# A macaron block (expert layer, attention, expert layer): order of the routing, of the slot loads and of six row maxima

## The edit

- Layer 1's routing: `turns` (`ZT`, `LG`, `BD`) of batch 0 come first; then, for each batch n, the LN (`BZ`) and the turns of batch n + 1 are put between the parts of batch n's routing. `KEYS` moves from behind batch 1 into batch 3's routing, the table of pass 0 (`TB`) and the count of pass 1 (`CNT`) move ahead of the shared halves.
- SP's queue, layer 1: the pads of pass 1 go between tiles 11 and 12 of pass 0 instead of behind tile 19. In both layers the four result loads of a pass alternate with the loads of two tiles each instead of preceding twelve tiles. Layer 2's pads stay where they were.
- Table of pass 1: three steps per tile, not two. Layer 1, pass 1: `CB` of the four groups every other tile from the 7th on; `MOM`, `LN`, `Z`, `YT`, `PROJ` one to four tiles earlier; `Z` and `YT` one tile apart, not two.
- Six of the `M` (four of tile 0, two of tile 1 of the first unit) move beside the last six tiles. They take the two ring banks in place of the three others; `claim`, `use_of` and the new `freed_of` count them. DVE frees them with `m_freed`.
- Layer 2: the shared halves start directly behind batch 7's LN. Its turns, routing steps, `EX`, `POS` and scatters, the `RECIP` of the last attention group, `POST`, and the moments of batch 8 are spread over halves 1 to 11; LN, turns and routing of batch 8 over tiles 0 to 9, its scatters over tiles 10 to 13, the last table over tiles 10 to 14. `first_tiles` (first `WG`, `WD`, `TU`) come beside half 10. Each `SC` ahead of the tiles is paced by the half before it. `CF` every other tile.

```diff
-        first += [("IDS",)]
+        first += [("IDS",)] + turns(0)
         for n in range(FIRST_BATCHES):
-            first += (spread_z(n) if n else []) + turns(n) + route_of(n, R0) + [("EX", n), ("POS", n)] + route_of(n, R1)
-            first += scatters(n) if n == 0 else [("CNT", 0), ("KEYS",)] if n == 1 else []
-        first += [("KV",)] + tabulate_of(0, TB) + scatters(1) + [("CNT", 1)]
+            z, t = (spread_z(n + 1), turns(n + 1, False)) if n + 1 < FIRST_BATCHES else ([], [])
+            first += route_of(n, R0) + z[:GT] + ([("KEYS",)] if n == 3 else []) + [("EX", n)] + z[GT:] + t[:2] + [("POS", n)] + t[2:]
+            first += ([("BD", 0, g) for g in BATCHES[n + 1][1]] if t else []) + route_of(n, R1)
+            first += scatters(0) if n == 0 else [("CNT", 0)] if n == 1 else tabulate_of(0, TB) if n == 2 else [("CNT", 1)]
+        first += [("KV",)] + scatters(1)
...
-        beside = {("T", G): sc[G:G + 1] + tb[2 * G:2 * G + 2] for G in range(2 * NT)}
-        for G, evs in ((NT + 7, [("CB", 0)]), (NT + 8, [("CB", 1)] + [("MOM", 0, t) for t in range(GT)] + [("LN", 0)]), (NT + 9, [("CB", 2)]),
-                       (NT + 10, [("CB", 3)]), (NT + 11, [("Z", 0)]), (NT + 13, [("YT", 0)]), (NT + 15, [("PROJ", 0)]), (NT + 16, [("PROJ", 1)])):
+        beside = {("T", G): sc[G:G + 1] + tb[3 * G:3 * G + 3] for G in range(2 * NT)}
...
+        early_m = maxima(0) + maxima(1)[:2]
+        E = len(early_m)
+        for G, evs in ((NT + 6, [("CB", 0)] + [("MOM", 0, t) for t in range(GT)]), (NT + 7, [("LN", 0)]), (NT + 8, [("CB", 1)]), (NT + 9, [("Z", 0)]),
+                       (NT + 10, [("YT", 0), ("CB", 2)]), (NT + 12, [("PROJ", 0), ("CB", 3)]), (NT + 14, early_m[:1]), (NT + 15, early_m[1:2]),
+                       (NT + 16, early_m[2:3] + [("PROJ", 1)]), (NT + 17, early_m[3:4]), (NT + 18, early_m[4:5]), (NT + 19, early_m[5:6])):
...
-        second = late + [("BR", m), ("BR2", m)] + spread_z(m) + turns(m, False) + [("RECIP", NG - 1)] + route_of(m, R0) + [("EX", m)] + [("BD", 1, g) for g in BATCHES[m][1]]
-        second += [("POS", m)]
-        chain = {("H", 1, 0): route_of(m, R1) + scatters(m)[:4], ("H", 1, 7): [("POST", NG - 1)] + moments(1, BATCHES[n][1]) + variance_of(n) + [("BR", n), ("BR2", n)] + scatters(m)[4:],
-                 ("H", 1, 9): spread_z(n) + turns(n), ("H", 1, 11): route_of(n, R0) + [("EX", n), ("POS", n)] + route_of(n, R1) + [("CNT", 3)]}
-        second += steps(halves(1, 0, 12), chain) + first_tiles(1)
+        second = late + [("BR", m), ("BR2", m)] + spread_z(m)
+        r_m, r_n, sc, tb = route_of(m, R1), route_of(n, R1), scatters(m), tabulate_of(3, TB)
+        chain = {("H", 1, 1): turns(m), ("H", 1, 2): [("RECIP", NG - 1)], ("H", 1, 3): route_of(m, 8), ("H", 1, 4): route_of(m, R0 - 8),
+                 ("H", 1, 5): [("EX", m), ("POS", m)], ("H", 1, 6): r_m[:6], ("H", 1, 7): r_m[6:] + sc[0:1], ("H", 1, 8): [("POST", NG - 1)] + sc[1:3],
+                 ("H", 1, 9): sc[3:4], ("H", 1, 10): moments(1, BATCHES[n][1]) + variance_of(n) + sc[4:5] + first_tiles(1),
+                 ("H", 1, 11): [("BR", n), ("BR2", n)] + sc[5:6]}
...
+        for at, evs in ((0, z[:2] + sc[6:7]), (1, z[2:] + sc[7:8]), (2, turns(n)), (3, route_of(n, 5)), (4, route_of(n, 5)), (5, route_of(n, 5)),
+                        (6, [("EX", n), ("POS", n)]), (7, r_n[:4]), (8, r_n[4:8]), (9, r_n[8:] + [("CNT", 3)]), (10, sc_n[0:1] + tb[0:3]),
+                        (11, sc_n[1:2] + tb[3:6]), (12, sc_n[2:3] + tb[6:9]), (13, sc_n[3:4] + tb[9:12]), (14, tb[12:])):
+            beside["T", 2 * NT + at] += evs
...
-                load_tiles(2 * ph, 0, NT)
-                pad(2 * ph + 1)
+                if ph == 0:
+                    load_tiles(0, 0, 12)
+                    pad(1)
+                    load_tiles(0, 12, NT)
+                else:
+                    load_tiles(2, 0, NT)
+                    pad(3)
                 load_tiles(2 * ph + 1, 0, ZRING)
                 results_landed(2 * ph)
                 for g in range(PG):
                     load_results(g)
-                load_tiles(2 * ph + 1, ZRING, NT)
+                    load_tiles(2 * ph + 1, ZRING + 2 * g, ZRING + 2 * g + 2)
+                load_tiles(2 * ph + 1, ZRING + 2 * PG, NT)
...
+            def claim(ev):
+                if use_of[ev] >= 2:
+                    last = ring_uses[use_of[ev] - 2]
+                    if last[0] == "M":
+                        pe.wait_ge(m_freed, max_of[last] + 1)
+                    else:
+                        pe.wait_ge(s_freed, freed_of[last] + 1)
+                return ring_bank(ev)
...
-                        if m == 0:
+                        if m == E:
                             pe.wait_ge(silu_ready, STEPS)
                             pe.wait_ge(y_scaled, 2 * NT)
```

More of the change, by code:

```diff
@@ L280, in build @@
         R0, R1 = 15, 12
+        NU = HI * NG
         def variance_of(n):
@@ L315, in build, with maxima @@
         first += first_tiles(0)
[L316 to L318 removed]
+        beside = {("T", G): sc[G:G + 1] + tb[3 * G:3 * G + 3] for G in range(2 * NT)}
+        M_ORDER = (2, 3, 0, 1)
+        def maxima(n):
+            return [("M", n // GT, n % GT, j) for j in M_ORDER] if n < NU * GT else []
+        early_m = maxima(0) + maxima(1)[:2]
[3 more added lines that the diff above has]
+                       (NT + 16, early_m[2:3] + [("PROJ", 1)]), (NT + 17, early_m[3:4]), (NT + 18, early_m[4:5]), (NT + 19, early_m[5:6])):
             beside["T", G] += evs
@@ L324, in build @@
         PER_GROUP = HI * KB
[L325 to L330, removed]
+        NK = HI * KB * NG
         behind_m = [None] * (4 * NK)
@@ L417, in build @@
         attention = []
-        attention += maxima(0) + maxima(1) + maxima(2) + maxima(3) + [("MT", 0), ("PROJ", 2)] + maxima(4) + maxima(5)
+        attention += (maxima(0) + maxima(1))[E:] + maxima(2) + maxima(3) + [("MT", 0), ("PROJ", 2)] + maxima(4) + maxima(5)
         attention += [e for k in range(NG * PER_GROUP) for e in step_events(k)]
@@ L434, in build, with ring_bank @@
         events = first + attention + second
-        use_of = {e: n for n, e in enumerate(e for e in events if e[0] in RING_KINDS)}
+        ring_uses = [e for e in events if e[0] in RING_KINDS or e in early_m]
+        use_of = {e: n for n, e in enumerate(ring_uses)}
+        freed_of = {e: n for n, e in enumerate(e for e in ring_uses if e[0] != "M")}
         assert all(sum(e == ev for e in events) == 1 for ev in use_of)
         max_of = {e: n for n, e in enumerate(e for e in events if e[0] == "M")}
-        def ring_bank(use):
-            return S_BANK[use % 2]
+        def ring_bank(ev):
+            return S_BANK[use_of[ev] % 2]
         def last_of_unit(e):
@@ L457, in build @@
         paced = dict(zip((e for e in first[:first.index(("GU", ("T", 0)))] if e[0] == "SC" and e[2]), in_step))
-        paced.update(zip(scatters(m)[1:4], [("GU", ("H", 1, k)) for k in (1, 2, 3)]))
-        paced.update(zip(scatters(m)[5:], [("GU", ("H", 1, 8)), ("GU", ("H", 1, 9)), ("LG", n, NG - 1)]))
+        half = None
+        for ev in second[:second.index(("GU", ("T", 2 * NT)))]:
+            if ev[0] == "GU":
+                half = ev
+            elif ev[0] == "SC" and half:
+                paced[ev] = half
         def downs_before(what):
@@ L653, in positions @@
                 pe.wait_ge(rt_step, n * RT + 15)
-                out = psum[:, claim(use_of["POS", n]), 0:bt * NE]
+                out = psum[:, claim(("POS", n)), 0:bt * NE]
                 mm(out, before[:], chosen[:, 0:bt, :].rearrange("p t e -> p (t e)"), start=True, stop=False)
@@ L783, in run @@
                             pe.wait_ge(q_ready, u + 1)
-                        if m >= 2 and m % 2 == 0:
-                            pe.wait_ge(m_freed, m - 1)
                         rows = slice(32 * j, 32 * j + 32)
-                        mm(bank(M_BANK[m % 3]), q_parts[rows, u % 2, qt * P:(qt + 1) * P], k_stack[rows, u % HI, :],
-                           start=True, stop=True).then_inc(m_filled, 1)
+                        if ev in early_m:
+                            if m == 0:
+                                pe.wait_ge(k_step, 3)
+                            mm(bank(claim(ev)), q_parts[rows, u % 2, qt * P:(qt + 1) * P], k_stack[rows, u % HI, :],
+                               start=True, stop=True).then_inc(s_filled, 1)
+                        else:
+                            if m > E and (m - E) % 2 == 0:
+                                pe.wait_ge(m_freed, m - 1)
+                            mm(bank(M_BANK[m % 3]), q_parts[rows, u % 2, qt * P:(qt + 1) * P], k_stack[rows, u % HI, :],
+                               start=True, stop=True).then_inc(m_filled, 1)
                     elif kind == "PROJ":
@@ L1125, in route @@
                 yield
-                dve.wait_ge(s_freed, use_of["POS", n] + 1)
+                dve.wait_ge(s_freed, freed_of["POS", n] + 1)
```

(2 more changed lines are left out.)

60 lines of the change are left out of this document (31 added, 29 removed).

## The computation

```
x = x + 0.5 * ffn(LN(x));  x = x + attn(LN(x));  x = x + 0.5 * ffn(LN(x))
ffn(z):  zn = LN(z) * ln_scale + ln_bias;  p = softmax(zn @ gate_w.T)        # 8 experts
         two largest p of each token, divided by (their sum + 1e-5) = weights w
         out = swiglu(z, shared) + sum over the two experts of w_e * swiglu(z, expert e)
         swiglu(z, Wg, Wu, Wd) = (silu(z @ Wg) * (z @ Wu)) @ Wd            # 128 -> 256 -> 128
attn(z): q, k, v = relu(z Wq' + b), relu(keys Wk' + b), relu(values Wv' + b); 16 heads of 8, 512 keys
         softmax(q k / sqrt(8)) v, rearranged, + z
```

## Baseline

| | us |
|---|---|
| median of 3 runs | 938.71 (933.99 to 940.28) |
| the profiled execution | 939.18, its span 937.4 |
| PE busy | 749.1 (80%) |
| DVE busy | 638.5 (68%) |
| ACT busy | 528.9 (56%) |
| POOL busy | 476.4 (51%) |
| mean granted clock of TensorE | 0.919 |

### Its profile

One profiled execution on the slowest core, in us unless ns is written; L12 is line 12 of the kernel. 1 busy time (PEld: TensorE's weight loads), 2 busy tenths in 40 slices (PEclk: granted clock), 3 DMA queues, 4 the chain that ended last, 5 costly groups with the idle time before them and its releaser, 6 DMA issues.

```text
span 937.4 us, 17241 instructions
## 1 busy us (share of the span) xinstructions
PE 749.1 (80%) x5089; PEld 470.1 (50%) x5089; DVE 638.5 (68%) x1460; ACT 528.9 (56%) x890; POOL 476.4 (51%) x618
## 2 busy tenths in 40 slices
PE   2648999788777988888888877888886979979891
PEld 2335778687762333333333323333324557879781
DVE  6237556645776788889889884998943455665763
ACT  3532334343433788888888886768884333435440
POOL 8656367744771426342523664166460625656552
PEclk9958999988995899999999997979997979999996
DMA  7411322325203000000000110000110122235334
GB/s 223 126 49 63 83 68 73 94 75 151 65 25 90 2 7 20 7 20 8 20 8 19 33 43 3 7 26 29 46 54 22 45 60 65 70 89 143 98 101 139
DMA packets 71763, 55.57 MB, mean 59 GB/s; under 512 B 14516, under 2 KB 64965, under 8 KB 71670
## 3 DMA queue, kind: packets, MB, share of 16 engines
q1 hardware_dynamic: 62454, 36.61, 14.2%
q0 software_dynamic: 9216, 17.86, 5.6%
HBM read 29.36 MB, written 24.79 MB: 58 GB/s over the span
## 4 chain that ended last, share of the span: by engine, by line
PE 47%; DVE 17%; ACT 12%; issue 9%; POOL 5%; SPq 4%; DMA 3%; DVEq 3%; POOLq 0%; ACTq 0%
PE psum L820 10%; DVE neg_max L1275 8%; PE psum L773 7%; ACT probs L918 7%; PE psum L756 4%; PE psum L713 4%; PE psum L723 4%; PE psum L787 4%; PE psum L749 3%; PE psum L709 3%; DVEq L1237 2%; PE psum L646 2%; PE psum L719 2%; ACT zrow L856 2%; PE psum L616 2%
## 5 line engine op out<-in xcount | busy, mean ns | idle before, releaser
L1275 DVE TENSOR_REDUCE neg_max<-psum 128x1 f32<-128x512 f32 x512 | 335.3, 684 | 64.1 <-PE psum L787 57.7
L918 ACT ACTIVATE probs<-psum 128x1024 f32<-128x1024 f32 x256 | 255.7, 1026 | 67.8 <-PE psum L773 63.9
L1369 POOL DMA_INDIRECT slot_rows<-zrow,slot x128 | 129.1, 1009 | 81.2 <-issue 32.3
L787 PE MATMUL psum<-k_stack,q_parts 32*128 32x512 f32 x512 | 134.3, 519 | 33.5 <-DVE neg_max L1275 32.6
L773 PE MATMUL psum<-q_full,k_stack 32*128 32x512 f32 x512 | 126.0, 497 | 27.2 <-ACT probs L918 21.4
L820 PE MATMUL psum<-probs,v_pad 128*32 128x512 f32 x1024 | 141.4, 625 | 0.3
L773 PEld LDWEIGHTS psum<-q_full,k_stack 32*128 32x128 f32 x512 | 49.1, 188 | 164.6 <-ACT probs L918 103.0
L1375 POOL DMA_INDIRECT result_rows<-yrow,zslot x80 | 80.5, 1006 | 83.1 <-ACT yrow L901 64.1
L893 ACT ACTIVATE work<-psum 128x512 f32<-128x512 f32 x112 | 66.8, 597 | 97.9 <-PE psum L713 55.8
L1228 DVE TENSOR_TENSOR work<-work,psum 128x512 f32<-128x512 f32 x112 | 75.5, 679 | 56.9 <-PE psum L749 44.2
L1256 DVE COPY w_down<-w 128x256 f32 x160 | 54.2, 339 | 75.0 <-issue 52.0
(11 more groups left out here) (179 smaller groups left out, 958.3 us busy)
## 6 DMA issues: line engine op xcount, KB each, us to landing
zrow<-result_rows SPq DMA_DIRECT2D x32, 256.0 KB, 4.7
zslot<-slot_rows SPq DMA_DIRECT2D x80, 72.0 KB, 1.8
probs<-slot_rows SPq DMA_DIRECT2D x80, 72.0 KB, 1.9
slot_rows<-padrow SPq DMA_DIRECT2D x34, 72.0 KB, 1.6
x<-in_x SPq DMA_DIRECT2D x8, 256.0 KB, 4.1
slot_rows<-zrow,slot POOLq DMA_INDIRECT x128, 2.3
acc<-acc SPq DMA_DIRECT2D x64, 32.0 KB
acc<-recip SPq DMA_DIRECT2D x32, 64.0 KB
```

The lines of the kernel that those rows point to most:

```text
L787: mm(bank(M_BANK[m % 3]), q_parts[rows, u % 2, qt * P:(qt + 1) * P], k_stack[rows, u % HI, :], start=True, stop=True).then_inc(m_filled, 1)
L918: nc.scalar.activation(probs[:, k % PRING, 2 * jp:2 * jp + 2, :], psum[:, b:b + 2, :], ACT.Exp, scale=float(DH) ** -0.5).then_inc(s_freed, 1)
L1275: reduce(neg_max[:, u % 2, qt, j:j + 1], bank(M_BANK[m % 3]), AX.X, ALU.max, negate=True).then_inc(m_freed, 1)
L1369: nc.gpsimd.indirect_dma_start(d["zd"], bass.IndirectOffsetOnAxis(ap=slot[:, k, tau:tau + 1], axis=0), zrow[:, k, tau, :], None).then_inc( ...
```

## Expected

Attention was taken as bound by DVE maxima and ACT exponentials, the rest by chains of waits with idle engines. From 939.18 us, layer 1's -26.6 and layer 2's -5.5 gave 907 (chance 0.56), range 890 to 924.

## Timing with the edit

New time over old: 0.9763, so faster.

The kernel after takes 916.37 us (median of 4 runs, 913.17 to 917.25) against 939.19 (4 runs, 933.99 to 940.28) beside it: ratio 0.9763, 95% interval 0.9732 to 0.9793, so 22 us shorter where 32 were forecast; 916 lies inside 890 to 924. The profiled execution has a span of 914.8 us (before 937.4) and a mean clock of 0.939 (0.919).

A forecast was written before the change was run, and what follows sets the result against it.

The forecast's parts named there:

- Bound and direction: Attention paced by DVE maxima and ACT exponentials, elsewhere chains with idle engines; faster by over 1% given 0.90.
- four signs of being wrong: Pads waiting beyond tile 5; pass 0's scatters past 80 us; several POOL waits in pass 1; attention's length off over 5.
- Routing: Layer 1: three seams of 11.6 instead of 13.85, KEYS 2.1 less, 3 before the first silu: -12 us.
- Pads: Pass 0 to pass 1: the 9.28 us wait for first slots goes, with its slow restart: -11.2 us.
- named as next late: Behind the removed pads wait, POOL's result scatters: 2.6 us per tile against 2.9 of PE.
- POOL keeps the time: Rival, 0.17: PE waits for POOL's backlog also at PROJ and the first maximum, half the transition's gain returns: 920.
- Result loads: Pass 1: the 4.52 us wait and 2.2 of slow matmuls go, 2 kept for late slot loads: -4.7 us.
- LN to PROJ: End of layer 1, pass 1: moved earlier, PE waits longer at YT for Z: +4 us, bounds 0 and +7.
- six maxima: Fewer maxima ahead of the first staging, -4.7 us; DVE's cost in the last tiles, +2.
- Attention: Only its entry was to change, its length not: 0; a change by more than 5 would be wrong.
- Layer 2: 26 us of routing seams removed, 20.9 returned beside halves and tiles; with slot and pad waits -5.5, bounds -14 and +4.
- table loads: Layer 2: one more change from Silu to Exp and back, 1.28 us a load, about half hidden: 2 us.

The follow-up runs named there:

- the four parts alone: Layer 1's routing, pads, result loads and layer 2, each put singly into the kernel before: ratios 0.9907, 0.9951, 0.9981 and 1.0005.
- the one without the pair: Kernel after with LN, Z, YT and PROJ at their old tiles and no early maxima: ratio to before 0.9733.
- Fillers for TensorE: Kernel after with useless matmuls in layer 1's routing (0.9713) or at the head of attention (0.9704); both, with layer 2's routing earlier, 0.9507.
- layer 2 pulled forward: Kernel after with layer 2's routing earlier among the halves and the last pass's pads ahead of tile 56's load: 0.9604, 900.31 us.

## Afterwards

### Why the prediction was right, and where it was off

*Bound and direction* held: the gain is made of waits on PE between stages, while attention keeps its work. None of the four signs of being wrong appeared, though attention's length, with 4.4 us, came near the 5 that I named.

*Routing* (-12; -12.6 in the trace) was right in mechanism, and in size up to tile 0; alone it is worth 8.7 to the whole kernel (5.6 to 11.9). Inside it two errors cancel: the seam came out at 11.0, not 11.6, and the first half at 61.95, not 64.5, while the 3 us behind it were 1.1. The scatters of pass 0 have landed at 75.6, but tile 0's slots are still loaded at 80.0, and PE waits 2.05 for them: that load also waits for DVE's split of the query weights (`KW`), done at 79.2.

*Pads* (-11.2; -9.6): the wait did not move, and the table was done at 120.6, in tile 5, the last that I allowed; SP had come to the pads at 119.4. The 1.6 missing are POOL, named as next late: tile 12's scatter holds the first load of pass 1. That is the rival "POOL keeps the time" in one place; the several waits it would need did not come.

*Result loads* (-4.7): the trace gives just that, by luck; alone it is 1.8 (-0.7 to 4.3). The step that failed is to take the wait and its slow restart of one execution as the price.

*LN to PROJ* (+4) *and six maxima* (-2.7): +7.0 and -5.0, 2.0 together against 1.3. The wait at YT was 3.20, under the 4 to 7 I named; instead a wait of 2.10 came from DVE's queue, and 10.2 us at 1.2 GHz behind the two. Undone, the pair is no loss.

*Attention* (0; +4.4) is the largest missing term. I treated its length as fixed because its work is; what moved is the clock. Whether the change makes that likelier is open (last section).

*Layer 2* (-5.5; -2.9 from the last AV to the end, and nothing alone, -2.3 to 3.4): 14.2 came off ahead of the first tile as forecast, but I put the return in the wrong place. Batch 8's 15 R steps, priced at most of 5.9, cost nothing in tiles 43 to 45. The 11.8 given back are: tiles 40 to 46 -1.6; `EX` and `POS` in tile 46 +3.8; tile 47 at 1.2 GHz +1.7; tiles 52 to 55 +3.7, where the product that PE's down matmuls wait for stands behind the table's three steps per tile on DVE; the wait for pads +4.4 with its restart, where I had 1.5 (SP stands 3.5 us at the pads for the table). The row was before me: pads follow the table, and the table was moved from tiles 40 to 46 to tiles 50 to 54. On the table loads the measured 1.28 each stands again: the first of the two in tile 46 lies in the chain ahead of PE's wait of 2.53, the second passes while PE is at its slow gate matmuls. The page that the prediction weighed against it (the Trainium skill, "ScalarE: Activation LUTs", "Table sets: the hidden batching unit") says to do all calls of one table set before switching; the trace agrees that a switch inside the tiles costs, at 1.28 a load and not at the page's 2.7 or so.

What stays open: the four parts alone add to 14.6 us (about 5.6 either way, from their intervals). The kernel that has just these four, the one without the pair, is 25.0 us shorter than before (21.8 to 28.2). So they are worth more together, by more than the intervals allow for, though the four were timed on one chip and it on another, each beside the kernel before. In the traces routing and pads do add up to tile 20: -11.7 and -9.2, the whole has -21.3. The clock explains a part at most: the time at 1.2 GHz, worked out as in the last section, falls by 44 us over the four together and by 52 in that kernel, and the 8 us between are some 3 us of time at the 0.34 found there, an estimate. The rest these runs do not settle.

### What to carry to other kernels

Price a wait with the clock behind it, and from more than one execution: here the same wait was 4.52, 2.66 and 2.73. When a chain is moved under other work, follow its last product to what waits for it (table, pads, slots), and place the chain by that, early, where the engine is idle, not late, where it merely fits. Fillers for TensorE raised its clock in both places, but time came of it ahead of tile 0 (5.9 us), once fewer of them stood in front of needed work in its queue, and 1.2 us or none at the head of attention.

### What the runs showed of the clock

Attention's code from the first AV to the last is the same in all 13 kernels. Its length was 398.3 or 398.4, 400.3 to 400.6, 402.6 or 402.7, and 404.9 us, and nothing in between. Windows of it (columns as in the earlier trace rows) of the kernel before, of the result loads alone, of after with two stretches of it, and of layer 2 pulled forward:

```profile
302.31:702.81 400.50, 340.94 (x2359) 129.95 (x2357) 334.07 (x662) 322.81 (x407) 186.60 (x303) 0.96 0.07 21
```

```profile
298.40:696.82 398.42, 338.78 (x2359) 129.06 (x2357) 334.14 (x662) 322.56 (x407) 186.65 (x303) 0.97 0.07 21
```

```profile
278.26:683.15 404.89, 343.35 (x2360) 130.26 (x2358) 334.62 (x662) 323.18 (x407) 186.81 (x303) 0.96 0.07 20
...
440.00:447.00 7.00, 6.00 (x32) 2.76 (x31) 3.18 (x6) 5.03 (x9) 0.44 (x1) 0.76 0.01 2
...
609.00:622.60 13.60, 12.32 (x54) 3.95 (x55) 7.08 (x13) 9.67 (x14) 9.90 (x15) 0.50 0.10 29
```

```profile
275.27:675.61 400.34, 340.80 (x2360) 130.04 (x2358) 334.07 (x662) 322.81 (x407) 187.09 (x303) 0.96 0.07 21
```

DVE's and ACT's busy times agree within 0.9 us; what differs is the granted clock. Summed over the stretches in which it is 0.50, the shortest have 23.7 us at 1.2 GHz in them, those of 400 have 29, those of 403 some 35 and the longest 33.7 to 37.0, so where a drop falls counts beside its length; in the kernel after a drop near 441 and a longer one at 609 are the extra ones. The length goes with how long the clock stays low behind the first AV: 3.2 us in the two of 398, 8.4 to 8.8 in the four of 400 (8.7 in the kernel before), 7.5 to 7.8 in the three of 403, and 6.3 to 6.5 in the four of 404.9 (6.4 in the kernel after). The kernel with layer 2 pulled forward has the same entry as after, but 8.4 and neither of the extra drops. So the 4.4 us are not the price of the new entry as such; they hang on where in it the clock rises. That this is chance is not shown: 404.9 came in four of the five kernels with the entry of after and in none of the six that enter with sixteen maxima, and there is one trace of each kernel. The Trainium skill, "TensorE: Matmul & The Clock Gate", "Part 1: The HAM clock gate (the "warmup" mystery)", says that the monitor runs free of the kernel, so that the same program meets it at another phase; 404.9 and 400.3 behind the same entry fit that, but do not prove it.

Between 31 executions of the kernel before the time follows the clock as well: with the time at 1.2 GHz worked out as 2 x (1 - mean clock) x span, 136 to 169 us, each us of it goes with 0.34 us of time, correlation 0.96. The kernel after has 106 to 112 us of it in its runs.
